# First products of the first two experts from plain loads of their whole w1, the other three groups gathered as before

## The chip, the cores and the metric

One core of one Trainium2 chip runs the program. The metric is device time of one execution in microseconds (us). The kernel before takes 64.45 us, the median of three executions (64.39 to 64.8).

## The reference, cut to what matters

The input x is 32 x 64 x 256. Along time, `c = cond + cumsum(relu(x) * 0.001)`, and a token's "spikes" are the steps of floor(c), divided by 0.001. A layer of 8 experts then takes the 2048 tokens of 256 channels:

```
logits = x_flat @ router_w.T; probs = softmax(logits); top_v, top_i = top_k(probs, 2)
for k in range(2): buf[slot] += x_flat * keep
h = gelu(einsum('ech,ehf->ecf', expert_in, w1), approximate=False)
y = einsum('ecf,efh->ech', h, w2); out += y[slot] * gate * keep
return x + out
```

w1 is 8 x 256 x 1024 and w2 is 8 x 1024 x 256, both float32. Nearly every row of spikes is zero. A few hundred (token, channel) events are not, and a zero row adds nothing to the output.

## The kernel before, in words

**Early part (to about 24 us).** x comes in eight loads of 256 KB. TensorE forms the running sums, VectorE and ScalarE take floors, and what is not zero is listed. The result is up to 256 token rows (`spikes`, two tiles of 128), their router logits, and the two places that each row takes.

**Expert part.** The eight experts are worked in four groups `d` of two experts (experts 2d and 2d+1, called the two sides). Each group has 128 pair slots, 64 to an expert. An event is one non-zero channel of one token at one expert. For a group, `make_lanes(e)` on VectorE builds a selection matrix, `make_map(d)` on TensorE multiplies it with the events' channel, base and pair number, and `make_index(d)` on VectorE turns this into row numbers of w1. `gather(d)` on GpSimd then fetches just those rows of w1 (4 KB each) by an indirect DMA into `w1_got[:, d, :]`, which ScalarE has cleared before (`clear_got`). `pair_events(d)` builds the 128 x 128 matrix event to pair slot, and `hidden(d)` on TensorE multiplies: eight float32 products with 128 x 128 stationary pieces of `w1_got` and 128 moving columns, into two halves of four. ScalarE takes the gelu of each half, and `project(d)` multiplies with `w2_sb` (16 products of 256 moving columns, the two sides in different halves of the output partitions). `take_pairs` fetches gates and rows for all pairs, and `combine(d)` sends y back to token rows.

**Order on TensorE.** It is written out by hand: four times `make_map(d)` with three filler products (`keep_warm(3)`, line 532) behind each, then hidden(0), project(0), take_pairs, hidden(1), hidden(2), project(1), combine(0), hidden(3), project(2), combine(1), project(3), combine(2), combine(3).

**Order on the SP queue (lines 386 to 398).** cond, the eight loads of x, w2 of experts 0 to 4 (1 MB each), a wait until all four gathers have landed (line 392), w2 of experts 5 to 7, and the copy of the whole of x_sb to the output (line 396, 2 MB; semaphore `copied`). GpSimd waits for `copied` (line 517) and for the sums of line 1158 before it scatters the changed rows into the output (line 520), because the scatter must not be overtaken by the copy. The scatters end the program.

**Order on VectorE.** After `ev_info` (line 1043) come lanes 0 and 1, index 0, lanes 2 and 3, small copies, `shifted`, pair events 0, lane 4, index 1 and so on to index 3, then the gates, and the 16 matrices `pair_map` (line 1114) that take_pairs needs.

Of the kernel before, what the change touches and what calls it, by code (L numbers as in the profile page):

```python
# [9 lines left out]
I32 = mybir.dt.int32  # L10
U32 = mybir.dt.uint32
ALU = mybir.AluOpType
# [13 lines left out]
def adaln_ffn_kernel(nc, x, cond, router_w, w1, w2, out):  # L26
# [22 lines left out]
    WARM_START = 8  # L49
    WARM = (3, 3, 3, 3)  # L50
    WARM_MID = (2, 2, 2, 1, 1, 2)
# [11 lines left out]
    with ExitStack() as ctx:  # L63
        def sb(name, shape, dt=F32):
            return ctx.enter_context(nc.sbuf_tensor(name, shape, dt))
# [4 lines left out]
        def sem(name):  # L70
            return ctx.enter_context(nc.semaphore(name))
# [98 lines left out]
        spare_theta = spare_sb[:, :, :].rearrange("p j c -> p (j c)")  # L170
        ev_pair = sb("ev_pair", [P, D, PAIRS])
        map_got = sb("map_got", [P, D, MI])
        pair_map = sb("pair_map", [P, ST, E, HALF], BF16)
        w1_index = sb("w1_index", [P, D], I32)
        w1_got = sb("w1_got", [P, D, FFN])
        w2_sb = sb("w2_sb", [P, E, FC, H])

        hT = spare_theta[:, 0:2 * FC * PAIRS].rearrange(
            "p (d f n) -> p d f n", d=2, f=FC)
        y = rate[:, 0, :, :]  # L180
        y_hi = sb("y_hi", [PAIRS, 2, H], F32R)
# [129 lines left out]
        paired = sem("paired")  # L311
        w1_in = [sem(f"w1_in{i}") for i in range(D)]
        h_ready = sem("h_ready")
# [50 lines left out]
        verdict_ps = bank[6][0:1, 0:1]  # L364
        MAP = [bank[i][:, 0:MI] for i in (0, 1, 6, 7)]
        OUT = [bank[t][:, 0:H] for t in range(ST)]
# [17 lines left out]
        @block.sync  # L384
        def _(sp):
            sp.dma_start(cond3[0:B, :], cond).then_inc(small_in, 16)
            for g in range(XG):
                sp.dma_start(x_sb[:, 2 * g:2 * g + 2, :], x_tiles[:, 2 * g:2 * g + 2, :]).then_inc(x_in[g], 16)
            for e in range(E):
                if e == E - 3:  # L390
                    for d in range(D):
                        sp.wait_ge(w1_in[d], 16)
                sp.dma_start(w2_sb[:, e, :, :], w2[e].rearrange("(f p) c -> p f c", p=P)).then_inc(w2_in[e], 16)
            for g in range(XG):
                sp.wait_ge(x_in[g], 16)
            sp.dma_start(out_tiles, x_sb[:, :, :]).then_inc(copied, 16)
            sp.wait_ge(copied, 16)
            sp.wait_ge(verdict_set, 1)
            with sp.If(sp.value_load(verdict[0:1, 0:1]) != P * NV):
                sp.wait_ge(added, 16 * ST)  # L400
                with sp.Fori(0, TILES) as j:
                    sp.wait_ge(g_rates, j + 1)
                    sp.dma_start(g_x[:, :], x_tiles[:, bass.ds(j, 1), :].rearrange("p a c -> p (a c)")).then_inc(gx_in, 16)
                with sp.Fori(0, E // 2) as pair:
                    for side in range(2):
                        e = pair * 2 + side

                        sp.wait_ge(y_mm, pair * (2 * NQ) + 1)
                        sp.dma_start(g_w1[:, side, :, :], w1[bass.ds(e, 1), :, :].rearrange("e (k p) f -> p (e k) f", p=P)).then_inc(w_in[side], 16)
                        sp.dma_start(g_w2[:, side, :, :], w2[bass.ds(e, 1), :, :].rearrange("e (k p) c -> p (e k) c", p=P)).then_inc(w_in[side], 16)  # L410
                sp.wait_ge(y_add, E * NQ * GQ + 1)
                sp.dma_start(out_tiles, g_acc[:, :, :]).then_inc(out_done, 16)
                sp.wait_ge(out_done, 16)
            sp.wait_ge(added, 16 * ST)

        @block.gpsimd
        def _(pool):
# [80 lines left out]
            def gather(d):  # L498
                pool.wait_ge(cleared, d + 1)
                pool.wait_ge(indexed, d + 1)  # L500
                g.indirect_dma_start(  # L501
                    out=w1_got[:, d, :], out_offset=None, in_=w1_rows[:, :],
                    in_offset=bass.IndirectOffsetOnAxis(ap=w1_index[:, d:d + 1], axis=0),
                    bounds_check=E * H - 1, oob_is_err=False, compute_op=ALU.bypass).then_inc(w1_in[d], 16)

            for d in range(D):
                gather(d)
# [20 lines left out]
        def _(pe):  # L528
# [124 lines left out]
            def make_map(d):  # L653

                n = 0
                if d == 0:
                    pe.wait_ge(channels_set, 1)
                    pe.wait_ge(pairs_set, 1)
                for e in (2 * d, 2 * d + 1):
                    pe.wait_ge(maps_set, e + 1)  # L660
                    for t in range(ST):
                        mm = nc.tensor.matmul(MAP[d], ev_lane[:, t, e, :], ev_info[:, t, e, :],  # L662
                                              start=(n == 0), stop=(n == 2 * ST - 1))
                        n += 1
                mm.then_inc(mapped, 1)

            def take_pairs():
                pe.wait_ge(info_set2, 1)
                pe.wait_ge(pairs_mapped, E)
                for d in range(D):  # L670
                    for side in range(2):
                        at = slice(side * HALF, (side + 1) * HALF)
                        for t in range(ST):
                            mm = nc.tensor.matmul(pair_ps[at, d, :], pair_map[:, t, 2 * d + side, :], pair_info[:, t, :, 2 * d + side],
                                                  start=(t == 0), stop=(t == ST - 1))
                mm.then_inc(pair_mm, 1)

            def hidden(d):

                pe.wait_ge(w1_in[d], 16)  # L680
                pe.wait_ge(map_out, d + 1)
                for half in range(2):
                    if d >= 2:
                        pe.wait_ge(h_done, 2 * (d - 2) + half + 1)
                    for i in range(CH):
                        f = half * CH + i
                        mm = nc.tensor.matmul(HID[d % 2][half][:, i * PAIRS:(i + 1) * PAIRS],  # L687
                                              w1_got[:, d, f * P:(f + 1) * P], ev_pair[:, d, :], start=True, stop=True)
                    mm.then_inc(h_ready, 1)

            def project(d):

                pe.wait_ge(map_out, D)
                if d >= 2:
# [27 lines left out]

            for d in range(D):
                make_map(d)
                keep_warm(WARM[d])
            hidden(0)
            project(0)
# [60 lines left out]
        def _(act):  # L788
# [4 lines left out]
            def clear_got(d):  # L793
                nc.scalar.copy(w1_got[:, d, :], zero1[:, 0:1].to_broadcast([P, FFN])).then_inc(cleared, 1)  # L794

            act.wait_ge(warm_set, 2)
            clear_got(0)
            act.wait_ge(masks, 5)
# [9 lines left out]
            def sign_floors(g):  # L808
                act.wait_ge(cums, g + 1)
                if g >= RING:  # L810
# [28 lines left out]
                                 bias=offset[B:2 * B, :]).then_inc(positions_set, 1)  # L839
            clear_got(1)  # L840
            def gelu(d):
# [17 lines left out]
            for t in range(ST):  # L859
                nc.scalar.activation(limit[:, t, :], first_two[:, :], ACT.Identity, scale=inactive[:, t:t + 1],  # L860
                                     bias=room_left[:, t:t + 1]).then_inc(limit_set, 1)
            clear_got(2)
            clear_got(3)
            act.wait_ge(shift_set, 1)
# [38 lines left out]
        def _(dve):  # L903
# [138 lines left out]
            dve.wait_ge(placed2, 1)  # L1042
            v.tensor_tensor(ev_info[:, :, :, 2], pair_place_ps, routed[:, :, :], ALU.mult).then_inc(pairs_set, 1)
            dve.wait_ge(vec, at_events)

# [5 lines left out]
            def make_index(d):  # L1051
                dve.wait_ge(mapped, d + 1)
                link(v.tensor_copy(map_got[:, d, :], MAP[d]))
                v.scalar_tensor_tensor(w1_index[:, d:d + 1], map_got[:, d, 0:1], 2 * d * H - 1 + FAR, map_got[:, d, 1:2],  # L1054
                                       ALU.add, ALU.add).then_inc(indexed, 1)

            def pair_events(d):
                v.tensor_scalar(ev_pair[:, d, :], slot1[:, 0:PAIRS], map_got[:, d, 2:3], None, ALU.is_equal).then_inc(map_out, 1)

# [7 lines left out]
            def rest_y(d):  # L1067
                dve.wait_ge(y_hi_set, d + 1)
                v.tensor_tensor(y_lo[:, d % 2, :], y[:, d % 2, :], y_hi[:, d % 2, :], ALU.subtract).then_inc(y_lo_set, 1)

            make_lanes(0)
            make_lanes(1)
            make_index(0)
            make_lanes(2)
# [5 lines left out]
                            ALU.subtract).then_inc(shift_set, 1)  # L1080
            pair_events(0)
            make_lanes(4)
# [28 lines left out]

            for e in range(E):
                for t in range(ST):
                    ins = v.tensor_scalar(pair_map[:, t, e, :], slot1[:, e % 2 * HALF:(e % 2 + 1) * HALF], ev_info[:, t, e, 2:3],
                                          None, ALU.is_equal)
                ins.then_inc(pairs_mapped, 1)
# [156 lines left out]
```

## Time and profile before

| what | value |
|---|---|
| median of 3 executions | 64.45 us (64.39 to 64.8) |
| the profiled execution's own time | 64.64 us |
| its span | 62.8 us |
| TensorE busy | 52.1 us, 83% of the span, 376 instructions |
| VectorE / ScalarE / GpSimd busy | 35.6 / 27.6 / 19.7 us |
| moved by DMA | 14.82 MB, 236 GB/s over the span |

Busy shares of this table are means over stages; the rows further down say what ends each stage. The profile's clock row is the clock granted to TensorE in tenths of full speed: 5 is 1.2 GHz, 9 stands for full speed, 2.4 GHz. The filler products of line 532 count as busy and compute nothing that is used, and one float32 product leaves two records, a weight load and a matmul each.

### The profile page before, as it was taken

The numbers are of one execution on the slowest core, as the hardware profiler recorded it, in microseconds if no ns is written. First come the engines' busy times: TensorE is split into PE (matmuls) and PEld (weight loads), VectorE is DVE, ScalarE is ACT, GpSimd is POOL, SyncE is SP. The second block draws the span as 40 slices with busy tenths as digits, with TensorE's granted clock in tenths as the row PEclk, the third lists the DMA queues.
The fourth block names the chain that finished last, engine by engine and source line by source line (L and its number), as shares of the span: only waits on it lengthen the run. The fifth ranks groups of instructions, "written<-read, shape, count | busy, mean of one in ns | idle before, by whom it ended". The sixth has DMA issues, their size and how long they took to land.

```text
span 62.8 us, 1164 instructions
## 1 busy us (share of the span) xinstructions
PE 52.1 (83%) x376; PEld 30.5 (49%) x376; DVE 35.6 (57%) x158; ACT 27.6 (44%) x46; POOL 19.7 (31%) x59
## 2 busy tenths in 40 slices
PE   3999999996739879999599999999999999990000
PEld 1325455562402524333584689865886576650000
DVE  3399998994587866999899048660500061242000
ACT  0499578844574696090033006820499720000000
POOL 6799893700020620248887000000000000004800
PEclk9999999999995555558999999999999999999955
DMA  0499999999999997014788429999999993000210
GB/s 0 112 356 328 308 293 315 372 347 355 332 349 348 348 349 223 22 31 154 175 318 321 154 75 320 299 331 369 344 358 383 387 389 108 0 0 0 87 59 10
DMA packets 13545, 14.82 MB, mean 236 GB/s; under 512 B 648, under 2 KB 13040, under 8 KB 13536
## 3 DMA queue, kind: packets, MB, share of 16 engines
q1 hardware_dynamic: 12608, 12.62, 61.4%
q0 software_dynamic: 816, 2.01, 9.9%
q10 hardware_dynamic: 112, 0.07, 0.5%
q8 instruction: 5, 0.08, 0.5%
q14 instruction: 4, 0.03, 0.2%
HBM read 13.08 MB, written 2.36 MB: 246 GB/s over the span
## 4 chain that ended last, share of the span: by engine, by line
PE 64%; DVE 11%; DMA 7%; issue 6%; POOL 4%; ACT 2%; POOLq 0%; DVEq 0%
PE bank L703 23%; PE bank L687 12%; PE bank L532 10%; DMA w_got<-in_L_ffn_w_dram,w_index 7%; PE bank L546 4%; POOL out_dram L520 3%; PE bank L551 3%; PE bank L543 3%; PE bank L562 2%; PE bank L719 2%; DVE floors L956 1%; PE bank L720 1%; ACT limit L860 1%; PE bank L713 1%; DVE x_lo L947 1%
## 5 line engine op out<-in xcount | busy, mean ns | idle before, releaser
L532 PE MATMUL bank<-ones_b 128*128 128x512 bf16 x37 | 14.5, 524 | 1.1 <-POOL ones_b L420 1.1
L703 PE MATMUL bank<-w_sb,spare_sb 128*64 128x256 f32 x128 | 14.9, 383 | 0.2 <-issue 0.2
L703 PEld LDWEIGHTS bank<-w_sb,spare_sb 128*64 128x64 f32 x128 | 8.8, 137 | 5.0 <-issue 0.6
L520 POOL DMA_INDIRECT out_dram<-floors,out_index x2 | 2.0, 1018 | 23.1 <-DVE floors L1158 22.8
L846 ACT ACTIVATE spare_sb<-bank 128x512 f32<-128x512 f32 x8 | 4.6, 593 | 9.0 <-PE bank L687 8.9
L687 PE MATMUL bank<-ev_pair,w_got 128*128 128x128 f32 x64 | 7.8, 278 | 0.7 <-DMA w_got<-in_L_ffn_w_dram,w_index 0.7
L687 PEld LDWEIGHTS bank<-ev_pair,w_got 128*128 128x128 f32 x64 | 7.4, 192 | 1.2 <-DMA w_got<-in_L_ffn_w_dram,w_index 1.2
L1065 DVE TENSOR_SCALAR rate<-bank,pair_gate 128x256 f32<-128x256 f32 x4 | 1.9, 484 | 9.5 <-PE bank L703 9.5
L501 POOL DMA_INDIRECT w_got<-in_L_ffn_w_dram,w_index x4 | 4.1, 1025 | 5.5 <-DVE w_index L1054 4.9
L532 PEld LDWEIGHTS bank<-ones_b 128*128 128x128 bf16 x37 | 3.5, 114 | 4.7 <-issue 2.9
L947 DVE SCALAR_TENSOR_TENSOR x_lo<-x_sb,x_hi 128x512 fp32r<-128x512 f32 x8 | 5.4, 686 | 0.1
L805 ACT ACTIVATE x_hi<-x_sb 128x512 fp32r<-128x512 f32 x8 | 4.7, 624 | 0.6 <-DMA x_sb<-in_x_dram 0.6
L794 ACT COPY w_got<-zero 128x1024 f32<-128x1024 f32 x4 | 4.1, 1038 | 0.0
L543 PE MATMUL bank<-x_hi,cum_r 128*128 128x512 f32 x8 | 3.9, 493 | 0.0
L878 ACT ACTIVATE x_over<-x_sb,x_bound 128x4096 bf16<-128x4096 f32 x1 | 3.7, 3706 | 0.0
L546 PE MATMUL bank<-x_lo,cum_r 128*128 128x512 f32 x8 | 3.5, 434 | 0.1
L812 ACT ACTIVATE floors<-bank,above 128x512 bf16<-128x512 f32 x4 | 2.7, 687 | 1.7 <-PE bank L551 1.7
L956 DVE TENSOR_SCALAR floors<-bank 128x512 bf16<-128x512 f32 x4 | 2.8, 689 | 1.3 <-PE bank L551 1.2
L873 ACT CAST y_hi<-rate 128x256 fp32r<-128x256 f32 x3 | 1.2, 402 | 4.6 <-DVE rate L1065 4.6
L551 PE MATMUL bank<-theta,spread 96*128 96x256 bf16 x16 | 3.2, 279 | 0.0
L1048 DVE TENSOR_SCALAR ev_lane<-slot,event_at 128x128 bf16<-128x128 bf16 x16 | 3.1, 249 | 0.0
L662 PEld LDWEIGHTS bank<-ev_info,ev_lane 128*128 128x128 bf16 x16 | 1.3, 115 | 2.5 <-issue 1.4
(217 smaller groups left out, 78.4 us busy)
## 6 DMA issues: line engine op xcount, KB each, us to landing
w_sb<-in_L_ffn_w_dram SPq DMA_DIRECT2D x8, 1024.0 KB, 11.2
x_sb<-in_x_dram SPq DMA_DIRECT2D x8, 256.0 KB, 5.1
out_dram<-x_sb SPq DMA_DIRECT2D x1, 2048.0 KB, 14.8
cond<-in_cond_dram ACTq DMA_DIRECT2D x2, 32.0 KB, 2.2
w_got<-in_L_ffn_w_dram,w_index POOLq DMA_INDIRECT x4
cond<-in_cond_dram SPq DMA_DIRECT2D x1, 32.0 KB, 1.9
x_rows<-in_x_dram,out_index POOLq DMA_INDIRECT x2
out_dram<-floors,out_index POOLq DMA_INDIRECT x2, 3.2
```

The costliest lines, as they stand in the source:

```text
L501: g.indirect_dma_start(out=w1_got[:, d, :], out_offset=None, in_=w1_rows[:, :], in_offset=bass.IndirectOffsetOnAxis(ap=w1_index[:, d:d + 1 ...
L520: g.indirect_dma_start(out=out_rows[:, :], out_offset=bass.IndirectOffsetOnAxis(ap=out_index[:, t:t + 1], axis=0), in_=ffn_out[:, t, :], i ...
L532: nc.tensor.matmul(bank[2][:, 0:4 * P], ones_b[:, :], ones_b[:, :].unsqueeze(1).to_broadcast([P, 4, P]), start=True, stop=True)
L543: nc.tensor.matmul(CUM[g % 4][:, 0:GW], cum_r[:, :], x_hi[:, g % RING, :, :].rearrange("p j c -> p (j c)"), start=True, stop=False)
L546: nc.tensor.matmul(CUM[g % 4][:, 0:GW], cum_r[:, :], x_lo[:, g % RING, :, :].rearrange("p j c -> p (j c)"), start=False, stop=False)
L551: mm = nc.tensor.matmul(CUM[g % 4][:, i * H:(i + 1) * H], spread[:, BPT * j:BPT * (j + 1), :].rearrange("k b t -> k (b t)"), theta3[:, :], ...
L687: mm = nc.tensor.matmul(HID[d % 2][half][:, i * PAIRS:(i + 1) * PAIRS], w1_got[:, d, f * P:(f + 1) * P], ev_pair[:, d, :], start=True, sto ...
L703: mm = nc.tensor.matmul(Y[d % 2][at, :], hT[:, d % 2, f, at], w2_sb[:, 2 * d + side, f, :], start=(f == 0), stop=(f == FC - 1))
L794: nc.scalar.copy(w1_got[:, d, :], zero1[:, 0:1].to_broadcast([P, FFN])).then_inc(cleared, 1)
L805: nc.scalar.activation(x_hi[:, g % RING, :, :].rearrange("p j c -> p (j c)"), x_sb[:, 2 * g:2 * g + 2, :].rearrange("p j c -> p (j c)"), A ...
L846: nc.scalar.activation(hT[:, d % 2, half * CH:(half + 1) * CH, :].rearrange("p f n -> p (f n)"), HID[d % 2][half][:, 0:CH * PAIRS], ACT.Ge ...
L947: v.scalar_tensor_tensor(x_lo[:, g % RING, :, :].rearrange("p j c -> p (j c)"), x_sb[:, 2 * g:2 * g + 2, :].rearrange("p j c -> p (j c)"), ...
```

## The change

The first products of group 0 (experts 0 and 1) no longer use gathered rows. The whole w1 of both experts (1 MB each) is loaded on the SP queue in four plain DMAs, right behind x and ahead of w2. Their homes are buffers that are free by then: `w1_got[:, 0, :]`, half of `rate`, and the upper half of `spare_sb`. In place of the event matrices, VectorE makes `pair_map` of experts 0 and 1 early (four instructions, with the row's activity as a second factor), `place_steps` on TensorE (eight bf16 products of 128 moving columns) brings the spikes of those pairs, channel by pair slot, into PSUM, and ScalarE copies them to `pair_steps`. `whole_hidden(half, side)` then multiplies over all 256 channels: for one half and one side, four outputs with two float32 products each (128 x 128 stationary, 64 moving columns), so 32 products in all where hidden(0) had eight. The order on TensorE becomes place_steps, whole_hidden(0, 0), make_map(1), whole_hidden(0, 1), make_map(2), whole_hidden(1, 0), make_map(3), whole_hidden(1, 1), project(0) and then as before. Map 0, lanes 0 and 1, index 0, pair events 0, gather 0, the clearing of its buffer and the twelve fillers of the maps are gone. On the SP queue only w2 of experts 0 to 2 is issued at once; the wait is now for the gathers of groups 1 and 2, and w2 of experts 3 to 7 and the copy stand behind it. MAP of group d moves one bank down its list.

```diff
-    WARM = (3, 3, 3, 3)
+    FIRST_W2 = 3
+    HELD_FOR = 2
...
+        spare_w1 = spare_theta[:, 2 * FC * PAIRS:2 * FC * PAIRS + KC * FFN].rearrange("p (k f) -> p k f", k=KC)
+        w1_whole = [[w1_got[:, 0, :], rate[:, 2:RING, :, :].rearrange("p r a c -> p (r a c)")],
+                    [spare_w1[:, k, :] for k in range(KC)]]
...
+        w1_in = [sem(f"w1_in{i}") for i in range(1, D)]
...
+            for e in range(2):
+                for k in range(KC):
+                    sp.dma_start(w1_whole[e][k], w1[e, k * P:(k + 1) * P, :]).then_inc(w1_whole_in[e], 16)
             for e in range(E):
-                if e == E - 3:
-                    for d in range(D):
+                if e == FIRST_W2:
+                    for d in range(HELD_FOR):
                         sp.wait_ge(w1_in[d], 16)
                 sp.dma_start(w2_sb[:, e, :, :], w2[e].rearrange("(f p) c -> p f c", p=P)).then_inc(w2_in[e], 16)
...
-            for d in range(D):
+            for d in range(1, D):
                 gather(d)
...
+            def place_steps():
+
+                pe.wait_ge(lead_paired, 2)
+                for k in range(KC):
+                    for t in range(ST):
+                        mm = nc.tensor.matmul(pair_steps_ps[:, k, :], spikes[:, t, k * P:(k + 1) * P],
+                                              pair_map[:, t, 0:2, :].rearrange("p e n -> p (e n)"),
+                                              start=(t == 0), stop=(t == ST - 1))
+                mm.then_inc(pair_steps_mm, 1)
+
+            def whole_hidden(half, side):
+
+                pe.wait_ge(w1_whole_in[side], 16 * KC)
+                pe.wait_ge(pair_steps_set, 1)
+                for i in range(CH):
+                    f = half * CH + i
+                    for k in range(KC):
+                        mm = nc.tensor.matmul(HID[0][half][:, i * PAIRS + side * HALF:i * PAIRS + (side + 1) * HALF],
+                                              w1_whole[side][k][:, f * P:(f + 1) * P],
+                                              pair_steps[:, k, side * HALF:(side + 1) * HALF],
+                                              start=(k == 0), stop=(k == KC - 1))
+                if side:
+                    mm.then_inc(h_ready, 1)
...
-            for d in range(D):
-                make_map(d)
-                keep_warm(WARM[d])
-            hidden(0)
+            place_steps()
+            whole_hidden(0, 0)
+            make_map(1)
+            whole_hidden(0, 1)
+            make_map(2)
+            whole_hidden(1, 0)
+            make_map(3)
+            whole_hidden(1, 1)
             project(0)
...
-            clear_got(0)
+            clear_got(1)
...
             clear_got(2)
+            act.wait_ge(pair_steps_mm, 1)
+            nc.scalar.copy(pair_steps[:, :, :], pair_steps_ps).then_inc(pair_steps_set, 1)
             clear_got(3)
...
+            dve.wait_ge(pairs_set, 1)
+            for e in range(2):
+                for t in range(ST):
+                    ins = v.tensor_scalar(pair_map[:, t, e, :], slot1[:, e * HALF:(e + 1) * HALF], ev_info[:, t, e, 2:3],
+                                          info[:, t, 1:2], ALU.is_equal, ALU.mult)
+                ins.then_inc(lead_paired, 1)
...
-            make_lanes(0)
-            make_lanes(1)
-            make_index(0)
             make_lanes(2)
             make_lanes(3)
...
-            pair_events(0)
...
-            for e in range(E):
+            for e in range(2, E):
```

## Rows read from the trace of the kernel before

**Rows 1.** Chain of waits, 23.9 us to its end: start us, length us, what.
```profile
23.93 0.87 PE bank L532 x2
...
24.84 0.23 PE bank L662 x2
25.07 0.02 issue
...
25.29 0.17 DVE w_index L1054
...
26.33 4.22 DMA w_got<-in_L_ffn_w_dram,w_index
...
30.59 2.05 PE bank L687 x16
32.64 1.88 PE bank L703 x16
...
36.62 0.23 PE bank L674 x15
36.85 3.77 PE bank L687 x32
40.62 3.60 PE bank L703 x32
...
44.90 1.78 PE bank L687 x16
...
54.57 0.31 PE bank L719
...
56.03 0.44 DVE floors L1158
...
57.36 1.03 POOL out_dram L520
```

**Rows 2.** Timeline of the SP queue (start us, length us, issues) and the page's landing time.
```profile
35.94 2.51 SPq L393 DMA_DIRECT2D w_sb<-in_L_ffn_w_dram  x3
...
38.74 3.63 SPq L396 DMA_DIRECT2D out_dram<-x_sb  x1
...
out_dram<-x_sb SPq DMA_DIRECT2D x1, 2048.0 KB, 14.8
```

**Rows 3.** Page, 40 slices of 1.57 us each: granted clock, and GB/s moved.
```profile
PEclk9999999999995555558999999999999999999955
GB/s 0 112 356 328 308 293 315 372 347 355 332 349 348 348 349 223 22 31 154 175 318 321 154 75 320 299 331 369 344 358 383 387 389 108 0 0 0 87 59 10
```

**Rows 4.** Instructions by line, float32 weight loads: duration ns min/median/max, first and last start.
```profile
L589 PEld LDWEIGHTS bank<-events,tri x4: 128/132/133, 16.9 to 17.0; 32*64 32x64 f32 x4
...
16.88 0.30 PEld L589 LDWEIGHTS bank<-events,tri 32*64 32x64 f32 x4 [0.80 <-issue]
...
L687 PEld LDWEIGHTS bank<-ev_pair,w_got x64: 186/192/192, 30.6 to 46.3; 128*128 128x128 f32 x64
```

**Rows 5.** Timeline of VectorE, ScalarE and GpSimd: start us, length us, instructions.
```profile
23.96 0.18 DVE L1043 TENSOR_TENSOR ev_info<-bank,routed 128x16 bf16<-128x16 f32 x1
24.05 0.73 DVE L1048 TENSOR_SCALAR ev_lane<-slot,event_at 128x128 bf16<-128x128 bf16 x4
...
29.57 0.22 DVE L1054 SCALAR_TENSOR_TENSOR w_index<-map_got 128x1 int32<-128x1 f32 x1
...
32.09 2.46 DVE L1114 TENSOR_SCALAR pair_map<-slot,ev_info 128x64 bf16<-128x64 bf16 x16
...
21.21 0.37 ACT L857 CAST spikesT<-bank 128x256 bf16<-128x256 f32 x1
22.54 1.97 ACT L794 COPY w_got<-zero 128x1024 f32<-128x1024 f32 x2
...
30.91 1.00 POOL L501 DMA_INDIRECT w_got<-in_L_ffn_w_dram,w_index  x1 [0.30 <-issue]
```

More of the change, by code:

```diff
@@ L170, in adaln_ffn_kernel @@
         spare_theta = spare_sb[:, :, :].rearrange("p j c -> p (j c)")
-        ev_pair = sb("ev_pair", [P, D, PAIRS])
-        map_got = sb("map_got", [P, D, MI])
+        ev_pair = sb("ev_pair", [P, D - 1, PAIRS])
+        map_got = sb("map_got", [P, D - 1, MI])
+        pair_steps = sb("pair_steps", [P, KC, PAIRS])
         pair_map = sb("pair_map", [P, ST, E, HALF], BF16)
-        w1_index = sb("w1_index", [P, D], I32)
+        w1_index = sb("w1_index", [P, D - 1], I32)
         w1_got = sb("w1_got", [P, D, FFN])
@@ L311, in adaln_ffn_kernel @@
         paired = sem("paired")
-        w1_in = [sem(f"w1_in{i}") for i in range(D)]
+        w1_whole_in = [sem(f"w1_whole_in{i}") for i in range(2)]
+        w1_in = [sem(f"w1_in{i}") for i in range(1, D)]
+        lead_paired = sem("lead_paired")
+        pair_steps_mm = sem("pair_steps_mm")
+        pair_steps_set = sem("pair_steps_set")
         h_ready = sem("h_ready")
@@ L364, in adaln_ffn_kernel @@
         verdict_ps = bank[6][0:1, 0:1]
-        MAP = [bank[i][:, 0:MI] for i in (0, 1, 6, 7)]
+        MAP = [bank[i][:, 0:MI] for i in (1, 6, 7)]
+        pair_steps_ps = bank[3][:, 0:KC * PAIRS].rearrange("p (k n) -> p k n", k=KC)
         OUT = [bank[t][:, 0:H] for t in range(ST)]
@@ L498, in gather @@
             def gather(d):
-                pool.wait_ge(cleared, d + 1)
-                pool.wait_ge(indexed, d + 1)
+                pool.wait_ge(cleared, d)
+                pool.wait_ge(indexed, d)
                 g.indirect_dma_start(
                     out=w1_got[:, d, :], out_offset=None, in_=w1_rows[:, :],
-                    in_offset=bass.IndirectOffsetOnAxis(ap=w1_index[:, d:d + 1], axis=0),
-                    bounds_check=E * H - 1, oob_is_err=False, compute_op=ALU.bypass).then_inc(w1_in[d], 16)
-            for d in range(D):
+                    in_offset=bass.IndirectOffsetOnAxis(ap=w1_index[:, d - 1:d], axis=0),
+                    bounds_check=E * H - 1, oob_is_err=False, compute_op=ALU.bypass).then_inc(w1_in[d - 1], 16)
+            for d in range(1, D):
                 gather(d)
@@ L655, in make_map @@
                 n = 0
-                if d == 0:
+                if d == 1:
                     pe.wait_ge(channels_set, 1)
@@ L659, in make_map @@
                 for e in (2 * d, 2 * d + 1):
-                    pe.wait_ge(maps_set, e + 1)
+                    pe.wait_ge(maps_set, e - 1)
                     for t in range(ST):
-                        mm = nc.tensor.matmul(MAP[d], ev_lane[:, t, e, :], ev_info[:, t, e, :],
+                        mm = nc.tensor.matmul(MAP[d - 1], ev_lane[:, t, e, :], ev_info[:, t, e, :],
                                               start=(n == 0), stop=(n == 2 * ST - 1))
@@ L668, in take_pairs @@
                 pe.wait_ge(info_set2, 1)
-                pe.wait_ge(pairs_mapped, E)
+                pe.wait_ge(pairs_mapped, E - 2)
                 for d in range(D):
@@ L676, in take_pairs @@
                 mm.then_inc(pair_mm, 1)
+            def place_steps():
[18 more added lines that the diff above has]
+                    mm.then_inc(h_ready, 1)
             def hidden(d):
-                pe.wait_ge(w1_in[d], 16)
-                pe.wait_ge(map_out, d + 1)
+                pe.wait_ge(w1_in[d - 1], 16)
+                pe.wait_ge(map_out, d)
                 for half in range(2):
@@ L687, in hidden @@
                         mm = nc.tensor.matmul(HID[d % 2][half][:, i * PAIRS:(i + 1) * PAIRS],
-                                              w1_got[:, d, f * P:(f + 1) * P], ev_pair[:, d, :], start=True, stop=True)
+                                              w1_got[:, d, f * P:(f + 1) * P], ev_pair[:, d - 1, :], start=True, stop=True)
                     mm.then_inc(h_ready, 1)
             def project(d):
-                pe.wait_ge(map_out, D)
+                pe.wait_ge(map_out, D - 1)
                 if d >= 2:
@@ L839, in _ @@
                                  bias=offset[B:2 * B, :]).then_inc(positions_set, 1)
-            clear_got(1)
             def gelu(d):
@@ L1051, in make_index @@
             def make_index(d):
-                dve.wait_ge(mapped, d + 1)
-                link(v.tensor_copy(map_got[:, d, :], MAP[d]))
-                v.scalar_tensor_tensor(w1_index[:, d:d + 1], map_got[:, d, 0:1], 2 * d * H - 1 + FAR, map_got[:, d, 1:2],
+                dve.wait_ge(mapped, d)
+                link(v.tensor_copy(map_got[:, d - 1, :], MAP[d - 1]))
+                v.scalar_tensor_tensor(w1_index[:, d - 1:d], map_got[:, d - 1, 0:1], 2 * d * H - 1 + FAR, map_got[:, d - 1, 1:2],
                                        ALU.add, ALU.add).then_inc(indexed, 1)
             def pair_events(d):
-                v.tensor_scalar(ev_pair[:, d, :], slot1[:, 0:PAIRS], map_got[:, d, 2:3], None, ALU.is_equal).then_inc(map_out, 1)
+                v.tensor_scalar(ev_pair[:, d - 1, :], slot1[:, 0:PAIRS], map_got[:, d - 1, 2:3], None, ALU.is_equal).then_inc(map_out, 1)
             def take_y(d):
```

## The prediction

> **What bounds the kernel now.** I read the chain of waits first, then the SP queue's timeline, then the slices of DMA traffic. In the chain of waits [rows 1] one piece of the expert part is neither compute nor issue: the gather of group 0 takes 4.22 us, from 26.33 to 30.55 us, and hidden(0) starts behind it at 30.59. From the end of its map (25.07) to that landing it is 5.48 us. From 30.59 on TensorE is the chain almost without a gap, to 55.9 us. Then come the sums (56.03, 0.44 us) and the scatters, the first at 57.36. A second branch is not on the chain, but near it. The SP queue holds three pieces of w2 and the 2 MB copy back until the last gather has landed; they go out from 35.94 us, the copy is issued at 38.74 and lands 14.8 us later, at 53.54 [rows 2]. The scatters need it. The sums are there at 56.47, so this branch has a slack of 2.9 us only. The slices [rows 3] show why it takes so long: from slice 24 to slice 32 the engines move 299 to 389 GB/s, all they move anywhere, while from slice 16 to 18 (25 to 30 us) they move 22, 31 and 154.
>
> **The change, part by part.**
>
> *Early traffic.* x, 2 MB of w1 and three pieces of w2 are 7 MB, as were x and five pieces of w2 before. They end near 24.5 us as now [rows 3], the w1 pieces first (4 MB at about 330 GB/s, by 14 us). I cost this at nothing; the cover is that w1 is wanted only at 26.3.
>
> *place_steps.* ev_info ends at 24.14 [rows 5]. Sixteen pair_map instructions take 2.46 us, 0.154 each, so four take 0.62, ending at 24.85 with a semaphore. The fillers end at 24.80 [rows 1]. Eight bf16 products of 128 columns follow; a filler of 512 columns takes 0.435 us at this granted clock (0.87 for two), so 128 columns take 0.109 and eight 0.87: 25.75. The ScalarE copy of 256 columns out of PSUM takes 0.37 as spikesT did [rows 5]; with two hand-overs whole_hidden(0, 0) starts at 26.3. ScalarE's first clear of the pair ends at 23.5; the second (1 us) now follows the copy and ends at 27.4, before gather 3 wants it. The exponential and the gelu table behind it end near 29, before the first gelu (30.3).
>
> *whole_hidden.* 32 products with 128 x 128 float32 weights and 64 moving columns. No row has this shape. Half the columns of hidden would suggest half its time; hidden(1) and (2) take 3.77 us for 16 products, 0.236 each [rows 1], so 0.118. But the weights are whole. Where almost nothing moves (line 589, one column), four float32 loads of 64 columns take 0.30 us, the last 0.13 of it the duration of one: 0.056 from start to start [rows 4]. For 128 columns that is 0.112, and two loads a product make 0.224, nearly the 0.236 of hidden. So loading sets the pace, whatever moves. I take 0.236 (the same weights, the same two records), 1.89 us for each of the four calls and 7.5 us for all, where hidden(0) took 2.05; the lower bound is 0.118.
>
> [...]
>
> *Maps and gathers.* They now stand between the calls. Map 1 ends at 26.3 + 1.9 + 0.25 = 28.45, map 2 at 30.6, map 3 at 32.75. Lanes 2 and 3 (0.73) follow pair_map and are ready at 25.7; lane 5 waits behind index 1 but comes at 29.3. Data come 5.48 us after a map: group 1 at 33.9, group 2 at 36.1, group 3 at 38.2. The gate of the SP queue therefore opens at 36.1, where it was 35.94.
>
> *TensorE behind that.* whole_hidden(1, 1) ends at 34.65; project(0) runs to 38.25, where it now ends at 36.6. take_pairs: before, from the end of index 3 (29.79) to the end of pair_map (34.55) VectorE took 4.75 us; with 12 matrices 4.15, so from 33.15 ready at 37.3, hidden. Hidden(1), (2) end at 42.3.
>
> *SP queue and w2: what is late next.* Behind the gate now stand five pieces of w2 instead of three, 2.1 MB more, at 350 GB/s (the mean of slices 26 to 29 [rows 3]) 6.0 us. Gather 3 and the two row gathers are now partly behind the gate as well, at most 0.65 MB; most of it runs in the some 1.3 us before w2 starts to flow (issued at 35.94, and slice 23, to 37.7, still moves only 75 GB/s [rows 2, 3]), so I take 0.6 us. So the copy lands at 53.54 + 0.16 + 6.0 + 0.6 = 60.3, 3.8 us behind the 56.47 at which the sums release the scatters now. TensorE's own branch: w2 of expert 3 (issued at 36.1, wanted at 42.3) lands about there; w2 of expert 7, the third MB behind the gate, now comes near 35.94 + 1.3 + 3.15 MB at 340 GB/s = 46.5, and then 6.8 later, at 53.3, so project(3) starts there and not at 50.97 (54.57 less 3.60). It ends at 56.9, and the 1.9 us from there to the sums' end [rows 1] give 58.8. The copy comes last.
>
> Sum: 64.64 + 3.8 = 68.4 for the profiled execution, which was 0.2 above the median of the runs: 68.2 us.
>
> **Rivals.**
>
> *Loads don't bind* (0.118 a product). Map 2 ends at 28.7 (lane 5 then limits), the gate opens at 34.2, the copy lands at 58.3: 66.3 us. For it: half the columns move, and line 589 is one small group. Against it: 0.056 from start to start, and that the clock is 0.5 until slice 17 [rows 3], at which 64 columns need as long as 128 at full clock. [...]
>
> *The clock stays at 1.2 GHz.* It fell to 0.5 at about 19 us and rose at about 28.5, in the stretch with twelve fillers [rows 3], which go. If loads also halve their pace at the low clock, whole_hidden(0, 0) takes 1.9 more and the gate opens at 38.0: 70.1. If the clock rises only in project(0), this takes 3.6 more on TensorE, the chain there has no waits for w2 left, and its sums end near 61.7: 69.7. Against it: TensorE is busy without a pause from 26.3.
>
> *Faster, because the transfers keep up.* TensorE's branch then decides. With the fast products project(0) starts at 30.85 and not at 32.64, and all behind it moves 1.8 forward: 62.7. The point: the copy must have landed by 54.7. From a gate at 34.2, with 1.3 us to start and 1.2 to land (slice 33, from 51.8, moves only 108, and the copy lands at 53.54), 7.3 MB in 18.0 us need 408 GB/s; the best slice has 389, so this needs traffic that no row shows, or a gate near 30.6.
>
> *No change.* The fast products and the added 2.1 MB at 388 GB/s: the copy lands at 57.2, 65.0 us.
>
> That the change doesn't do what it says would mean that w1 is not there at 26.3. That has 12 us of room.
>
> **How the numbers follow.** Forecast (loads bind, copy last) 0.60; loads don't bind 0.17; low clock 0.12; no change 0.05; faster 0.06. The range 66.0 to 70.7 takes in the first three except the tails of the third, and the bound of 0.118. Within 1% (0.65 us) is about what a measurement can't tell from no change: slower 0.89, same 0.05, faster 0.06.
>
> **What would show it.** whole_hidden: 64 weight-load records at 0.11 to 0.12 us from start to start (right), or 0.06 (the first rival). The wait of the SP queue ends at 36 us or not. The copy lands at 60 us, and the first scatter starts some 0.9 us behind it with its wait put down to the copy, not to line 1158. project(3) waits about 2 us for w2 before it starts near 53. The clock row at 5 beyond slice 19 would speak for the second rival. The prediction is wrong if the copy lands before the sums, so that only TensorE counts, or if the gather takes far less than 5.48 us from its map.

## The result, and the profile after

The changed kernel takes 73.86 us, the median of ten executions (72.91 to 74.4), the kernel before 64.4 us on the same chips (63.94 to 64.84). The ratio is 1.142, with a 95% interval of 1.136 to 1.148; it is taken over the faster executions of both kernels, while the two medians alone give 1.147. The forecast was slower, 68.2 us, with a range of 66.0 to 70.7: the sign was right, and 9.5 us were lost where 3.8 had been expected. The profiled execution took 73.25 us, with a span of 71.5 us.

The chain of waits after, from place_steps to its end (start us, length us, what; line 708 is whole_hidden, 675 make_map, 739 project, 723 hidden, 1201 the sums that the scatters wait for), answers to [rows 1]:

```profile
24.39 0.93 DVE pair_map L1088 x4
...
25.37 0.62 PE bank L696 x4
...
26.53 3.65 PE bank L708 x16
30.18 0.09 PE bank L675 x4
30.26 3.52 PE bank L708 x16
...
37.46 3.52 PE bank L708 x16
40.98 4.73 PE bank L739 x32
45.71 0.23 PE bank L687 x16
45.94 3.77 PE bank L723 x32
...
60.06 3.60 PE bank L739 x32
...
65.12 0.44 DVE floors L1201
...
66.45 1.03 POOL out_dram L533
```

The whole difference arises ahead of take_pairs. That stood at 36.62 us and now stands at 45.71, 9.09 later; the sums stood at 56.03 and now stand at 65.12, again 9.09 later. From take_pairs to the sums both kernels take 19.41 us. Within the 9.09, whole_hidden ends 8.34 us later than hidden(0) did (40.98 against 32.64), and project(0) with the gap in front of its second half takes 0.75 more.

One call of whole_hidden, eight products, takes 3.5 us where I had 1.9. The records of its line, and the page's clock row, in slices of 1.79 us, answer to [rows 3, 4] (an instruction row is duration ns min/median/max, first and last start):

```profile
L708 PEld LDWEIGHTS bank<-pair_steps,spare_sb x32: 290/333/333, 30.1 to 40.5; 128*128 128x128 f32 x32
L708 PE MATMUL bank<-pair_steps,spare_sb x32: 421/421/454, 30.1 to 40.6; 128*128 128x64 f32 x32
...
PEclk9999999999955555555555559999999999999997
GB/s 0 184 363 321 309 305 415 419 368 339 348 348 349 110 0 0 0 0 69 220 73 138 56 385 358 330 348 350 349 347 349 349 371 375 382 125 2 14 113 11
```

Before, the clock was low from slice 12 to 17 (19 to 28 us). After, it is low from slice 11 to 23, 20 to 43 us: through all four calls and into project(0). From whole_hidden's start on TensorE had a record in flight all the time, so its busy row shows 9 while the clock row shows 5. A weight load of 128 float32 columns lasts 333 ns and not 192.

The stretches say the same (us; busy us and count of PE, PEld, DVE, ACT, POOL; granted clock, DMA share, GB/s):

```profile
26.50:30.20 3.70, 3.67 (x21) 3.70 (x21) 0.32 (x2) 2.42 (x4) 0.00 (x0) 0.50 0.00 0
30.20:33.80 3.60, 3.60 (x24) 3.60 (x21) 1.17 (x7) 0.00 (x0) 1.09 (x1) 0.50 0.14 24
...
41.00:45.70 4.70, 4.70 (x42) 2.90 (x44) 1.33 (x10) 0.60 (x1) 1.04 (x2) 0.76 1.01 352
```

The SP queue answers to [rows 2]: the gate opens at 39.16 us (35.94 before), and the copy is issued at 50.95 and lands 14.0 us later, at 64.95.

```profile
39.16 11.48 SPq L406 DMA_DIRECT2D w_sb<-in_L_ffn_w_dram  x5
...
50.95 2.66 SPq L409 DMA_DIRECT2D out_dram<-x_sb  x1
...
out_dram<-x_sb SPq DMA_DIRECT2D x1, 2048.0 KB, 14.0
```

So two branches end within 0.6 us of each other: the sums at 65.56 and the copy at 64.95. The profile puts the scatters' wait down to the sums. Which of the two costs what can't be read from this trace. The experiments separate them.

### The profile page after: what moved, and what is told of

Read it like the earlier page. It is cut to its first block, busy times and chain, and to the rows that moved or that the text cites. A ratio compares the mean times of both kernels' runs of the same rounds, so it can differ in the third digit from the quotient of the medians.

```text
span 71.5 us, 1232 instructions
## 1 busy us (share of the span) xinstructions
PE 61.1 (85%) x412; PEld 41.9 (59%) x412; DVE 35.0 (49%) x151; ACT 26.8 (37%) x46; POOL 19.0 (27%) x58
## 4 chain that ended last, share of the span: by engine, by line
PE 75%; DVE 9%; issue 5%; ACT 4%; POOL 3%; DVEq 0%; POOLq 0%; ACTq 0%
PE bank L739 22%; PE bank L708 20%; PE bank L545 8%; PE bank L723 8%; PE bank L559 3%; POOL out_dram L533 3%; PE bank L564 2%; PE bank L556 2%; PE bank L575 2%; PE bank L755 2%; DVE pair_map L1088 1%; DVE floors L997 1%; PE bank L756 1%; ACT limit L899 1%; PE bank L749 1%
## 5 line engine op out<-in xcount | busy, mean ns | idle before, releaser
L545 PE MATMUL bank<-ones_b 128*128 128x512 bf16 x25 | 10.1, 531 | 1.1 <-POOL ones_b L433 1.1
L708 PE MATMUL bank<-pair_steps,spare_sb 128*128 128x64 f32 x32 | 7.3, 423 | 0.0
L708 PEld LDWEIGHTS bank<-pair_steps,spare_sb 128*128 128x128 f32 x32 | 7.0, 330 | 0.0
L723 PE MATMUL bank<-ev_pair,w_got 128*128 128x128 f32 x48 | 5.8, 277 | 0.0
L708 PE MATMUL bank<-pair_steps,w_got 128*128 128x64 f32 x16 | 5.1, 425 | 0.6 <-ACT pair_steps L903 0.6
L723 PEld LDWEIGHTS bank<-ev_pair,w_got 128*128 128x128 f32 x48 | 5.5, 192 | 0.0
L708 PE MATMUL bank<-pair_steps,rate 128*128 128x64 f32 x16 | 5.1, 421 | 0.0
L545 PEld LDWEIGHTS bank<-ones_b 128*128 128x128 bf16 x25 | 2.5, 116 | 3.9 <-issue 2.5
L708 PEld LDWEIGHTS bank<-pair_steps,w_got 128*128 128x128 f32 x16 | 4.3, 327 | 0.8 <-issue 0.8
L708 PEld LDWEIGHTS bank<-pair_steps,rate 128*128 128x128 f32 x16 | 4.4, 333 | 0.0
```

The lines of the kernel that those rows point to most:

```text
L545: nc.tensor.matmul(bank[2][:, 0:4 * P], ones_b[:, :], ones_b[:, :].unsqueeze(1).to_broadcast([P, 4, P]), start=True, stop=True)
L708: mm = nc.tensor.matmul(HID[0][half][:, i * PAIRS + side * HALF:i * PAIRS + (side + 1) * HALF], w1_whole[side][k][:, f * P:(f + 1) * P], p ...
```

## The experiments

Theory A: whole_hidden is paced by its float32 weight loads, which follow TensorE's clock, and the clock stayed at 1.2 GHz. Theory B: the 2 MB more behind the gate of the SP queue cost time by themselves. Theory C: the clock stayed low because the maps' fillers are gone. Ratios below are to the kernel before, timed on the same chip.

**e1_fill8: the clock raised ahead of whole_hidden.**

```diff
             place_steps()
+            keep_warm_in(0, 8)
             whole_hidden(0, 0)
```

`keep_warm_in(0, 8)` is eight 128x512 bf16 products into bank 0.

> The changed kernel with eight filler products (128x512 bf16, into a bank that is free) between place_steps and whole_hidden(0, 0). Theory A (the 128-column float32 weight loads pace whole_hidden, and their pace follows TensorE's clock, which stays at 1.2 GHz in the changed kernel): the fillers take 3.5 us at the low clock, some 0.5 of it beside the ScalarE copy; if the clock rises in them, each call of whole_hidden takes 1.9 us instead of 3.55 and project(0) 3.6 instead of 4.7, so that whole_hidden(1, 1) ends near 37.3 instead of 40.98 us and the sums come near 61 instead of 65.6. Theory B (the SP queue's transfers end nearly as late: the copy landed at 65.0 us): map 2 ends only 0.4 us earlier, so the copy lands near 64.6 and the time falls by no more than 1 us, to about 73. Rival (the clock stays low whatever is in front, or the 0.44 us a product have nothing to do with it): 3 us slower, about 77.

Measured: 73.04 us (72.61 to 75.32), ratio 1.131 (1.122 to 1.140). TensorE's timeline (start us, length us, instructions; line 714 is whole_hidden, 745 project):

```profile
29.05 0.33 PE L714 MATMUL bank<-pair_steps,w_got 128*128 128x64 f32 x2
29.22 0.39 PE L714 MATMUL bank<-pair_steps,rate 128*128 128x64 f32 x2
29.44 0.39 PE L714 MATMUL bank<-pair_steps,w_got 128*128 128x64 f32 x2
...
36.63 3.67 PE L745 MATMUL bank<-w_sb,spare_sb 128*64 128x256 f32 x32
...
47.35 3.67 PE L745 MATMUL bank<-w_sb,spare_sb 128*64 128x256 f32 x30 [2.47 <-DMA w_sb<-in_L_ffn_w_dram]
...
59.94 3.67 PE L745 MATMUL bank<-w_sb,spare_sb 128*64 128x256 f32 x30 [1.62 <-DMA w_sb<-in_L_ffn_w_dram]
```

With the clock at 1.00 from 29 us on, a product takes 0.22 us from start to start, twice as fast, and project(0) starts at 36.6 instead of 41.0 although the fillers take 3.2 us and whole_hidden starts 2.7 us later. That is theory A, and the load pace of 0.056 us for 64 columns read from line 589 before [rows 4] is now seen directly, at 0.11 for 128. Then the gain is given back: projects 1 and 3 wait for w2, and the sums come at 65.06, not near 61 as expected. The gate is no earlier either: the gather of group 2 starts at 34.21 us (35.12 in the changed kernel), but the gate opens at 39.84 (39.16). Theory B holds too, as the second branch.

**e2_wide: twice the moving columns.**

```diff
-  HID[0][half][:, i * PAIRS + side * HALF:i * PAIRS + (side + 1) * HALF],
+  HID[0][half][:, i * PAIRS:(i + 1) * PAIRS],
-  pair_steps[:, k, side * HALF:(side + 1) * HALF],
+  pair_steps[:, k, :],
```

> The changed kernel with 128 moving columns in every product of whole_hidden instead of 64, both sides' columns with one side's weights, so half of the first group's values are overwritten. Theory A (loads pace the products): at 1.2 GHz 128 columns in four passes need 0.427 us, as much as two loads, so a product still takes 0.43 to 0.44 us while the clock is low, and no more time is spent. Rival (the moving columns pace them): 0.85 us a product and 13 us more in all. Whether the clock rises with twice the moving columns is open: if it does within the first two calls, the later ones take 1.9 us, the sums come 4 to 8 us earlier, and the copy decides (about 69 to 73 us); if not, 73.9 us as it was.

Measured: 72.16 us (71.39 to 73.52), ratio 1.116 (1.105 to 1.127).

```profile
26.80 0.64 PE L708 MATMUL bank<-pair_steps,rate 128*128 128x128 f32 x2
27.23 0.63 PE L708 MATMUL bank<-pair_steps,w_got 128*128 128x128 f32 x2
27.66 0.63 PE L708 MATMUL bank<-pair_steps,rate 128*128 128x128 f32 x2
...
33.28 0.39 PE L708 MATMUL bank<-pair_steps,w_got 128*128 128x128 f32 x2
33.51 0.39 PE L708 MATMUL bank<-pair_steps,rate 128*128 128x128 f32 x2
...
PEclk9999999999995555559999999999999999999996
```

At the low clock a product of 128 moving columns takes 0.43 us, no more than one of 64 (3.52 us for eight, 0.44). Moving columns did not set the pace. The clock rose in the second call, between 31 and 32 us (0.64 over that stretch, 0.50 ahead of it, 1.00 behind it); with 64 columns it did not rise in 14 us of the same loads. TensorE is equally "busy" by its records in both. Why the clock rose in the one and not in the other is not shown.

**e3_half_load: half the weights.** One of the fillers in front writes bank 3, so that nothing unwritten is read.

```diff
-  HID[0][half][:, i * PAIRS + side * HALF:i * PAIRS + (side + 1) * HALF],
-  w1_whole[side][k][:, f * P:(f + 1) * P],
+  HID[0][half][0:HALF, i * PAIRS + side * HALF:i * PAIRS + (side + 1) * HALF],
+  w1_whole[side][k][:, f * P:f * P + HALF],
```

> The changed kernel with weight pieces of 128x64 instead of 128x128 in whole_hidden, 64 moving columns as before, so half of the first group's hidden values is left out (one of the fillers in front writes another bank; the number of fillers is the same). Theory A (loads pace the products): half the load, half the time, 0.213 us a product at the low clock and 1.75 us a call; whole_hidden(1, 1) ends near 34, not 41 us, and the gate of the SP queue opens 3.6 us earlier. Sums near 58.5, copy near 61.4 us: the copy decides, about 69.8 us (theory B). Rival (moving columns or something fixed per product pace it): 0.44 us a product still, 73.9 us.

Measured: 69.46 us (69.14 to 69.59), ratio 1.079 (1.072 to 1.086). The chain and the stretches (line 715 is whole_hidden):

```profile
26.45 1.94 PE bank L715 x16
...
44.62 11.83 DMA w_sb<-in_L_ffn_w_dram
56.49 3.67 PE bank L746 x30
```

```profile
26.45:28.40 1.95, 1.95 (x18) 1.83 (x19) 0.29 (x2) 1.93 (x3) 0.00 (x0) 0.50 0.00 0
28.60:30.50 1.90, 1.90 (x24) 1.81 (x25) 1.32 (x8) 0.60 (x3) 0.64 (x1) 0.75 0.00 0
```

With half the load and the same moving columns the first call, all of it at 0.50, takes 1.94 us, not 3.65. So the loads set the pace at the low clock too. Here the clock rises within the second call, between 29 and 30 us (0.72 over that stretch). With TensorE out of the way, the chain ends in a wait for w2: the sums end at 62.0 us and not near 58.5 as expected, 0.4 behind the copy. The time came out as forecast although the wait did not.

**e4_queue_only: theory B alone.** The kernel before, with the queue of the change; the four loads of w1 go to buffers that are free. One of these is written later by ScalarE, which has one more wait in front of that instruction, for these loads.

```diff
+            for e in range(2):
+                for k in range(KC):
+                    sp.dma_start(w1_whole[e][k], w1[e, k * P:(k + 1) * P, :]).then_inc(w1_whole_in[e], 16)
             for e in range(E):
-                if e == E - 3:
-                    for d in range(D):
+                if e == 3:
+                    for d in (1, 2):
                         sp.wait_ge(w1_in[d], 16)
...
             def check_x():
+                act.wait_ge(w1_whole_in[0], 16 * KC)
```

> The kernel before with nothing but the SP queue changed as in the change: the whole w1 of experts 0 and 1 is loaded too (2 MB, used by nothing), w2 of experts 0 to 2 ahead of the gate, the gate on the gathers of groups 1 and 2, w2 of experts 3 to 7 and the copy behind it. Theory B, with the numbers of the prediction: the gate opens about 1 us earlier (34.9), 2.1 MB more behind it are 6.0 us, gather 3 and the row gathers 0.6: the copy lands near 59.1, 2.7 us behind the sums of before: about 67.2 us. Rival (transfers keep up, all the loss is TensorE's): 64.5 us.

Measured: 67.96 us (67.69 to 68.06), ratio 1.055 (1.048 to 1.062), 3.7 us over the 64.22 of before beside it. Chain, timeline of the SP queue and page:

```profile
42.80 11.83 DMA w_sb<-in_L_ffn_w_dram
54.63 0.04 issue
54.67 3.67 PE bank L711 x30
...
59.79 0.44 DVE floors L1167
...
45.95 2.66 SPq L404 DMA_DIRECT2D out_dram<-x_sb  x1
...
out_dram<-x_sb SPq DMA_DIRECT2D x1, 2048.0 KB, 14.2
```

The gate opens at 35.3, the copy lands at 60.15, the sums come at 60.23. The prediction's term for the queue (3.8 us) was about right in size. Not all of the 3.7 us need be the queue's: in the profiled execution VectorE's first step on cond starts at 4.45 us and not at 3.90 as before, and the gather of group 0 at 26.97 and not at 26.33. The prediction had the copy last, though; in fact w2 of expert 7 lands 19.3 us behind the gate and not 17.2, so that the sums behind project(3) and the copy end together.

**e5_fill8_w5 and e8_w5: w2 of five experts ahead of the gate,** with the eight fillers (e5) and without (e8).

```diff
-    FIRST_W2 = 3
+    FIRST_W2 = 5
```

> The kernel with eight fillers ahead of whole_hidden, and w2 of experts 0 to 4 ahead of the gate of the SP queue, as the kernel before had it. Theory B (with the clock high, what is behind the gate decides, since in the eight-filler run project(3) waited 12.5 us of transfer for w2 of the last experts): TensorE's own chain then has no wait for w2 and the sums come near 60.0 instead of 65.1 us; the copy, 17.6 us behind a gate at 39.8, lands at 57.4. About 67.8 us, 5 us less than with three pieces ahead. Rival (volume, not its place, is what costs): 73 us.

Measured: 67.9 us (67.41 to 68.66), ratio 1.051 (1.041 to 1.061). The sums end at 60.30 us, the copy lands at 58.2.

```profile
59.86 0.44 DVE floors L1208
```

> The changed kernel, its own order on TensorE and no fillers, with w2 of experts 0 to 4 ahead of the gate. In the changed kernel the sums came at 65.56 and the copy landed at 65.0 us, and project(3) followed combine(1) without a wait. Theory A plus B (two branches that end within 0.6 us of each other, TensorE's a little later): the copy lands some 6 us earlier, the sums where they were, 73.5 us, a gain of no more than 0.5. Rival (the transfers decide alone): 68 to 70 us.

Measured: 73.05 us (72.93 to 73.97), ratio 1.137 (1.127 to 1.147), which can't be told from the changed kernel's 1.142. The copy lands at 59.2 us, 5.8 earlier than in the changed kernel. The chain:

```profile
40.76 4.55 PE bank L739 x32
...
64.70 0.43 DVE floors L1201
```

So neither cause shows its price alone: taking the low clock away with eight fillers leaves 1.131, taking the queue's delay away leaves 1.137, taking both leaves 1.051. The 1.131 holds 2.7 us by which the fillers put off whole_hidden. No run has the high clock without that price and three pieces of w2 ahead of the gate. If everything behind came up to 2.7 us earlier, it would take some 70.3 us, an estimate from e1's 73.04.

**e6_fill8_nogate: no gate at all** (`FIRST_W2 = E`, with the eight fillers).

> The kernel with eight fillers, and no gate at all on the SP queue: all of w2 and the copy follow each other at once. If the gathers share the engines with w2 without losing much, they still land before hidden(1) wants them near 40 us, and TensorE's chain decides: about 67.8 us, as with five pieces ahead of the gate. Rival (the gate is there for a reason: gathers beside a full queue come several us later): hidden(1) or project(0) wait, 69 to 73 us.

Measured: 68.4 us (67.77 to 69.63), ratio 1.058 (1.048 to 1.068), as with five pieces ahead. The gather of group 1 now takes 8.6 us to land while the queue moves 364 GB/s, and hidden(1) waits 0.43 us for it:

```profile
31.59 8.63 DMA w_got<-in_L_ffn_w_dram,w_index
40.27 3.84 PE bank L729 x32
```

The gate keeps the gathers short; here they had the time but for those 0.43 us.

**e7_before_nofill: theory C,** the kernel before with `WARM = (0, 0, 0, 0)`.

> The kernel before without its twelve fillers in the maps, and nothing else changed. Theory C (the change lost the high clock because the fillers of the maps are gone and nothing as dense stands in their place): the clock is still at 1.2 GHz when hidden(0) starts at 30.6; hidden(0) takes about 4 us instead of 2.05 and project(0) 1 to 3.6 us more: 67 to 69 us. Rival (the fillers of the maps don't matter): 64.3 us.

Measured: 66.68 us (66.29 to 66.9), ratio 1.034 (1.026 to 1.041). The fillers of the maps compute nothing and are worth 2.3 us here:

```profile
30.56 3.78 PE bank L687 x16
34.34 4.38 PE bank L703 x32
...
PEclk9999999999975555555555999999999999999995
```

hidden(0) takes 3.78 us for 2.05, and the clock rises only in project(0).

**e9_kept_clock: both causes away, at no cost that the runs show.** w2 as in e8, and more fillers where TensorE waits anyway.

```diff
-    WARM_MID = (2, 2, 2, 1, 1, 2)
+    WARM_MID = (4, 6, 4, 3, 3, 6)
```

> The changed kernel with w2 of experts 0 to 4 ahead of the gate, no fillers behind place_steps, and more fillers in the stretch from 15 to 25 us, where TensorE waits for other engines: (4, 6, 4, 3, 3, 6) in place of (2, 2, 2, 1, 1, 2). At full clock they take 0.216 us each and fit into its waits. Theory A (only the low clock and the load pace of 0.22 us a product at full clock cost time on TensorE): if the clock stays high, whole_hidden runs from 26.3 to 33.8 us, and the sums come 3 us earlier than in the run with eight fillers and the early w2: about 65 us, still no faster than the kernel before, because 32 products at 0.22 are 7 us where gather and hidden(0) together took 6.3. Rival (fillers in the waits don't keep the clock): they delay each step at the low clock, 72 to 76 us.

Measured: a median of 65.04 us over four executions (64.85 to 71.72), ratio 1.012 (1.003 to 1.021). Three of them took 64.85 to 65.05 us at a mean granted clock of 0.97 to 0.99; the fourth took 71.72 at 0.88, and no trace of it is kept. So it is not shown that these fillers keep the clock every time.

```profile
25.96 1.97 PE bank L708 x16
...
31.85 1.84 PE bank L708 x16
33.69 3.60 PE bank L739 x32
...
56.70 0.44 DVE floors L1201
...
PEclk9999999999999999999999999999999999999655
```

In the profiled execution the clock does not fall before the end, where TensorE has nothing left to do; it stays up in the 7.7 us of whole_hidden too. The sums come 8.0 us earlier than in e8, which differs by the fillers alone, and 0.7 us later than in the kernel before. The copy lands at 55.6 us, 1.5 ahead of the sums' end.

**e10_before_mid: the same fillers in the kernel before,** `WARM_MID = (4, 6, 4, 3, 3, 2)`.

> The kernel before with more fillers in the stretch from 15 to 24 us, (4, 6, 4, 3, 3, 2) in place of (2, 2, 2, 1, 1, 2). If they keep TensorE's clock high there, its small products between the steps of other engines end a little sooner: 0.2 to 1 us faster, 63.4 to 64.2 us. Rival (the clock falls all the same, and the fillers delay the steps behind them): 1 to 2 us slower.

Measured: 63.88 us against 64.35, ratio 0.997 (0.993 to 1.001).

```profile
PEclk9999999999999999999999999999999999999985
```

No difference that the interval lets one claim, although the clock is up from 19 to 28 us, where it was down before. This is as near as the runs come to a version that beats both. e10 is also the fairer rival for e9, which has nearly the same fillers: timed on the same chip, e9 is 1.1 us slower (64.97 against 63.88 us, means of the executions behind the two ratios).

## Why the prediction was right in sign and wrong in size

**The step that failed is the cost of whole_hidden.** I took "0.236 (the same weights, the same two records), 1.89 us for each of the four calls and 7.5 us for all". It measured 3.65 + 3 x 3.52 = 14.2 us. The mechanism of the step was right: e1 (64 columns, 0.22 us), e2 (128 columns, the same 0.43 as 64 at the low clock) and e3 (half the load, half the time) show that the loads pace the products. The pace itself was taken from rows at full clock, line 589 at 17 us and line 687 behind 30 us [rows 4], and used at 26 to 34 us, where the clock row of the kernel before stood at 5 up to 28 us [rows 3]. The fillers by which the prediction priced place_steps were taken "at this granted clock", the low one; the step behind it was not. A load follows the clock: 0.11 us for 128 columns at full clock, 0.22 at 1.2 GHz. The Trainium skill ("TensorE: Matmul & The Clock Gate", LDWEIGHTS) gives one price for a load, its columns over 1.2 GHz: an estimate of 0.107 us for 128 columns. That fits the 0.11 measured at full clock; at the low clock the measurement is twice that, and decides.

**The low-clock rival held the answer, and was priced too low.** It had two cases. The first gave the first call 1.9 us more and the later ones full clock: 70.1 us. The second had the clock rise only in project(0), which is what happened (near 43 us), but took 3.6 us for it: 69.7 us. That is the length of one project at full clock [rows 1]. Four calls at half pace, at the 1.9 us that the first case gave to one, are 7.6 by themselves. Against both stood the argument that TensorE "is busy without a pause from 26.3". It was busy in records, and the clock did not rise. Four calls at the low pace are 6.7 us over the 7.5 taken, and project(0) took 4.73 us where 3.60 was taken, 1.13 more. e7 shows that the twelve fillers, which I had named as gone, had been raising the clock, and e9 against e8 that the clock alone is worth 8.0 us once w2 is early: 7.1 by the end of whole_hidden, the rest in project(0).

**The end of the queue.** Predicted: gate at 36.1, copy at 60.3, copy last. The gate came at 39.16, because map 2 stands behind two calls that were 3.4 us longer, and the copy at 64.95, 25.8 us behind it (24.2 predicted). e4, with the gate at 35.3, lands the copy at 60.15, 24.9 us behind it, and costs 3.7 us. So the size of this term was near, with some luck: the gate of e4 was 0.8 us earlier than predicted and the transfer behind it 0.7 longer. It was made the forecast's last branch, and TensorE's passed it by 0.6 us. The prediction had named a copy that lands before the sums as a sign that it is wrong, and that sign came.

**Early terms.** pair_map took 0.93 us for four and not 0.62. place_steps took 0.62 us and not 0.87, but it is four products and not the eight that the section on the change and the prediction count: two halves of the channels by two tiles of rows, four records in the trace. By the prediction's own 0.109 us each they would have been 0.44. The two errors cancelled in part, and whole_hidden started at 26.53 (26.3 predicted). w1 was there in time. take_pairs and all behind it cost what they did before.

**The faster rival,** which asked that the transfers keep up, fails on TensorE too: e9, with the clock and the transfers both out of the way, is 1.012 (1.003 to 1.021), so at best level with the kernel before. 32 products at 0.23 us are 7.5 us; the gather and hidden(0) they replace took 4.22 and 2.05. Not shown is what whole_hidden would cost in another arrangement, such as the spikes as weights and w1 as the moving side; that was not tried.

## What to carry to other kernels

Before a duration is moved to another place in a kernel, read the granted clock in both places: a price taken at 2.4 GHz and used where the clock is at 1.2 was half the true one here, for weight loads as for moving columns. Here many products with few moving columns on full float32 weights cost their loads, and the clock stayed low while the busy row showed 9; fillers in stretches where TensorE waits anyway were worth 8 us in the changed kernel, and nothing that can be claimed in the kernel before. When two branches end together, remove both before calling either cheap: e1 and e8 alone gave about 1% each, both together 8%.

## What the runs showed of the hardware that was not expected

- A float32 weight load of 128 columns goes at 0.22 us from start to start at 1.2 GHz (0.44 for a product of two loads, changed kernel) and 0.11 at 2.4 GHz (0.22 for a product, e1 and e9); its recorded duration is 333 and 192 ns.
- The clock stayed at 0.50 through 14.2 us of back-to-back products with 64 moving columns on 128-column float32 weights (changed kernel), rose within the second call with 128 moving columns (e2) or with 64-column weights (e3), and did not fall in 7.7 us of the same work when it was high at the start (e9).
- The indirect gathers of the changed kernel land 4.2 to 5.7 us from issue, with the SP queue held back until the first two are in, and 8.2 to 8.4 us from issue with nothing held back (e6, 364 GB/s over the stretch).
